# End of the attention stage: order of the last scores, transposes and projections, and the PSUM banks they use

### Which function is being tuned?

```python
xn = _rms_norm(x, g_norm) * (1.0 + scale) + shift
q, k, v = split_heads(xn @ W_qkv)                      # 16 heads of 16
logits = einsum('bhqd,bhkd->bhqk', rms(q), rms(k)) * d ** (-0.5)
o = einsum('bhqk,bhkd->bhqd', softmax(logits), v)
y = o + o @ W_out
scale = max(max(abs(y)) / 127, 1e-8)                   # over all batches
qy = clip(round(y / scale), -127, 127)
...                                                    # w1, gelu, quantise, w2, then the second layer
```

### What does the change do?

The last batch uses banks 0 and 1 for its token transposes, bank 2 for its feature transposes and bank 3 for its projection. On TensorE the last scores (pair 31) and the last two `weigh` are issued before the third batch's weight transposes and projection; that projection now stands between the last batch's token and feature transposes, and two filler matmuls remain of six. On VectorE the maximum and the copy of the third batch's projection move behind the last batch's normalisation.

```diff
+        def token_bank(b, i):
+            return bank(6 + i) if b < B - 1 else bank(i)
+        def feature_bank(b):
+            return bank(6) if b < B - 1 else bank(2)
+        def y_bank(b):
+            return bank(7) if b < B - 1 else bank(3)
...
# VectorE
-            def move_y(b):
+            def max_y(b):
                 dve.wait_ge(y_ready, b + 1)
-                ins = dve.tensor_reduce(ymax[:, b:b + 1], bank(7), ...)
+                ins = dve.tensor_reduce(ymax[:, b:b + 1], y_bank(b), ...)
                 if b == B - 1:
                     step(ins)
                     column_max(ymax[:, :], 0)
+
+            def copy_y(b):
                 dve.tensor_copy(yT[:, :, S * b:S * b + S], ...)
...
+                if b == B - 1:
+                    max_y(B - 2)
                 move_oTn(b)
                 if b + 1 < B:
                     move_o(2 * b + 2)
                 if b == 2:
                     ternary_low(wsyn, 0)
-                if b == 3:
+                if b == B - 1:
+                    copy_y(B - 2)
                     ternary(wsyn, tsyn, 0, slice(0, HID))
                 if b == 1:
                     key_direction()
-                move_y(b)
-                if b + 1 < B:
+                if b != B - 2:
+                    max_y(b)
+                    copy_y(b)
+                if b < B - 2:
                     move_wT(b)
...
                 if b + 1 < B:
                     move_o(2 * b + 3)
+                if b == B - 2:
+                    move_wT(b)
...
# TensorE, tokens_first
                 if b == 0:
                     pe.wait_ge(kT_moved, T)
+                elif b == B - 1:
+                    pe.wait_ge(exp_done, B * PAIRS)
                 else:
                     pe.wait_ge(wT_moved, b)
                     pe.wait_ge(y_moved, b)
...
# TensorE, transpose_w
                 pe.wait_ge(oTn_moved, i + 1)
+                if i == B - 1:
+                    pe.wait_ge(wT_moved, B - 1)
...
# TensorE, the loop
-            for u in range(4, B * PAIRS + 7):
-                if u < B * PAIRS:
-                    scores(u)
-                if u >= 3 and u % 2 == 1 and u // 2 - 1 < 4 * B:
+            for u in range(4, B * PAIRS):
+                scores(u)
+                if u % 2 == 1:
                     weigh(u // 2 - 1)
                 b, d = u // PAIRS - 1, u % PAIRS
                 if b >= 0:
                     if d == 2:
                         tokens_first(b)
                     if d == 4:
-                        if b == B - 1:
-                            keep_warm(4, 0)
                         features_first(b)
-                    if d == 6:
-                        if b == B - 1:
-                            keep_warm(2, 0)
+                    if d == 6 and b < B - 2:
                         project_out(b)
                         transpose_w(b)
+            weigh(4 * B - 1)
+            transpose_w(B - 2)
+            tokens_first(B - 1)
+            project_out(B - 2)
+            features_first(B - 1)
+            keep_warm(2, 4)
+            project_out(B - 1)
+            transpose_w(B - 1)
```

More of the change, by code:

```diff
@@ L1062, in norm_o @@
                     dve.wait_ge(oTn_ready, t // TPB)
-                view = bank(6 + i).rearrange("p (h d) -> p h d", h=HEADS)
+                view = token_bank(t // TPB, i).rearrange("p (h d) -> p h d", h=HEADS)
                 step(dve.reciprocal(rsum[:, i, :], view[:, :, DH]))
@@ L1071, in move_oTn @@
                     dve.wait_ge(y_ready, b)
-                dve.tensor_copy(oTn[:, :], bank(6)).then_inc(oTn_moved, 1)
-            def move_y(b):
+                dve.tensor_copy(oTn[:, :], feature_bank(b)).then_inc(oTn_moved, 1)
+            def max_y(b):
                 dve.wait_ge(y_ready, b + 1)
-                ins = dve.tensor_reduce(ymax[:, b:b + 1], bank(7), AX.X, ALU.max, apply_absolute_value=True)
+                ins = dve.tensor_reduce(ymax[:, b:b + 1], y_bank(b), AX.X, ALU.max, apply_absolute_value=True)
                 if b == B - 1:
@@ L1079, in move_y @@
                     column_max(ymax[:, :], 0)
+            def copy_y(b):
                 dve.tensor_copy(yT[:, :, S * b:S * b + S],
-                                bank(7).rearrange("p (m n) -> p m n", m=KD)).then_inc(y_moved, 1)
+                                y_bank(b).rearrange("p (m n) -> p m n", m=KD)).then_inc(y_moved, 1)
             def column_max(src, n):
@@ L1447, in tokens_first @@
                     for g in range(4):
-                        ins = nc.tensor.transpose(bank(6 + i)[:, P * g:P * g + P],
+                        ins = nc.tensor.transpose(token_bank(b, i)[:, P * g:P * g + P],
                                                   oT[:, g // 2, S * (g % 2) + P * i:S * (g % 2) + P * i + P], ident[:, :])
@@ L1455, in features_first @@
                     for i in range(TPB):
-                        ins = nc.tensor.transpose(bank(6)[:, S * k + P * i:S * k + P * i + P],
+                        ins = nc.tensor.transpose(feature_bank(b)[:, S * k + P * i:S * k + P * i + P],
                                                   otm[:, i, P * k:P * k + P], ident[:, :])
@@ L1464, in project_out @@
                     for k in range(KD):
-                        ins = nc.tensor.matmul(bank(7)[:, S * m:S * m + S], wout[:, k, P * m:P * m + P],
+                        ins = nc.tensor.matmul(y_bank(b)[:, S * m:S * m + S], wout[:, k, P * m:P * m + P],
                                                oTn[:, S * k:S * k + S], start=(k == 0), stop=(k == KD - 1))
```

### What did one profiled run look like?

The page is one execution under the profiler, slowest core; times in us unless marked ns, Lnnn a source line. Parts: engine busy times, 40 slices in busy tenths (PEclk is TensorE's granted clock), DMA queues, the critical chain, the costliest instruction groups (busy, mean ns, idle before and its releaser), DMA issues.

```text
span 227.9 us, 3796 instructions
## 1 busy us (share of the span) xinstructions
PE 190.8 (84%) x1315; PEld 117.4 (52%) x1315; DVE 159.2 (70%) x316; ACT 157.4 (69%) x260; POOL 126.1 (55%) x230
## 2 busy tenths in 40 slices
PE   4999999797879999797987987778769796897990
PEld 2856566542444545452245554333335675676780
DVE  1457897789877777679988968574658586678313
ACT  3186987899748686066959332589999999883430
POOL 7104967829900005607910954576586675877983
PEclk9999999999999999999999999979799999799998
DMA  6899800000000000000000000000000000000112
GB/s 204 298 388 401 282 1 3 0 3 0 3 0 3 0 3 3 0 0 0 3 1 0 0 4 0 0 0 0 0 1 4 0 0 0 4 0 24 46 46 69
DMA packets 6675, 10.23 MB, mean 45 GB/s; under 512 B 640, under 2 KB 5504, under 8 KB 6528
## 3 DMA queue, kind: packets, MB, share of 16 engines
q1 hardware_dynamic: 6656, 9.99, 12.3%
HBM read 8.94 MB, written 1.05 MB: 44 GB/s over the span
## 4 chain that ended last, share of the span: by engine, by line
PE 44%; DVE 28%; ACT 17%; issue 7%; POOL 2%; POOLq 0%; ACTq 0%; DVEq 0%
PE banks L1689 9%; ACT vaug L830 8%; PE banks L1385 6%; PE banks L1433 4%; DVE gmax L1160 4%; PE banks L1465 3%; PE banks L1354 3%; PE banks L1389 3%; DVE early L1176 2%; ACT stacks L820 2%; PE banks L1417 2%; PE banks L1648 2%; DVE s L1001 2%; PE banks L1401 2%; ACT probs L839 2%
## 5 line engine op out<-in xcount | busy, mean ns | idle before, releaser
L717 ACT ACTIVATE probs<-banks,nbound 128x1024 f32<-128x1024 f32 x32 | 34.2, 1122 | 9.9 <-PE banks L1417 9.6
L830 ACT ACTIVATE vaug<-stacks,nt 128x1024 bf16<-128x1024 f32 (+1 forms) x32 | 33.2, 1049 | 1.7 <-POOL nt L567 1.7
L1689 PE MATMUL banks<-wfin,probs 128*128 128x256 f32 x128 | 31.2, 399 | 0.4 <-ACT probs L839 0.3
L1689 PEld LDWEIGHTS banks<-wfin,probs 128*128 128x128 f32 x128 | 24.8, 199 | 4.7 <-ACT probs L839 1.0
L1354 PE MATMUL banks<-ident_h 128*128 128x512 f16 x79 | 24.7, 448 | 2.9 <-DVE ident_h L931 2.9
L567 POOL TENSOR_SCALAR nt<-signs,plan,ntb 128x1 f32<-128x1 f32 x24 | 13.2, 552 | 9.3 <-ACT vaug L830 9.1
L1433 PE MATMUL banks<-probs,vaug 128*32 128x256 f32 x256 | 17.1, 385 | 0.2 <-ACT probs L717 0.2
L1385 PE MATMUL banks<-wqkv,xnT 128*128 128x512 f32 x32 | 16.0, 623 | 0.0
L1232 DVE SCALAR_TENSOR_TENSOR w1s<-stacks,tpos 128x1024 f32<-128x1024 f32 x8 | 10.2, 1276 | 7.3 <-POOL tpos L576 7.3
L1354 PEld LDWEIGHTS banks<-ident_h 128*128 128x128 f16 x79 | 8.5, 116 | 12.2 <-issue 5.6
L1417 PE MATMUL banks<-stacks 64*128 64x256 f16 x128 | 12.6, 274 | 2.6 <-ACT probs L717 1.4
(11 more groups left out here) (215 smaller groups left out, 493.8 us busy)
## 6 DMA issues: line engine op xcount, KB each, us to landing
row<-in_rows SPq DMA_DIRECT2D x1, 1536.0 KB, 10.5
xs<-in_x SPq DMA_DIRECT2D x4, 256.0 KB, 6.5
w1s<-in_w SPq DMA_DIRECT2D x1, 1024.0 KB, 12.8
w2s<-in_w SPq DMA_DIRECT2D x1, 1024.0 KB, 9.8
wsyn<-in_wsyn_t SPq DMA_DIRECT2D x1, 1024.0 KB, 11.3
wfin<-in_wout_t SPq DMA_DIRECT2D x1, 1024.0 KB, 13.7
out_x<-late SPq DMA_DIRECT2D x8, 128.0 KB, 1.7
wqkv<-in_w_qkv SPq DMA_DIRECT2D x1, 768.0 KB, 5.7
```

Of the source, the lines that this page charges most:

```text
L717: nc.scalar.activation(probs[:, u % 4, :], pairs[u % 2][:, :], ACT.Exp, bias=nbound[:, 0:1], scale=DH ** -0.5 / QK_SCALE ** 2).then_inc(ex ...
L830: nc.scalar.activation(junk[:, len(counts) % 8, COLUMNS[i]], zp[:, t, COLUMNS[i]], ACT.Sign, bias=at, accum_out=signs[:, t, i:i + 1]).then ...
L1689: ins = nc.tensor.matmul(out_bank(t), hT[:, t % 2, P * f:P * f + P], tfin[:, f, :], start=False, stop=(f == FT - 1))
```

### How long did it take before?

| | before |
|---|---|
| time, median of 3 runs | 229.57 us (228.28 to 230.41) |
| time of the profiled execution | 229.69 us |
| its span in the profile | 227.9 us |
| PE busy, of the span | 190.8 us (84%) |
| DVE busy | 159.2 us (70%) |
| ACT busy | 157.4 us (69%) |
| POOL busy | 126.1 us (55%) |
| chain that ended last | PE 44%, DVE 28%, ACT 17%, issue 7% |

### Faster or slower?

Change in run time: -0.56%.

| | before | changed |
|---|---|---|
| time, median of 20 runs each | 229.56 us (227.34 to 230.41) | 227.97 us (226.15 to 229.24) |
| ratio | | 0.9944, 95% interval 0.9918 to 0.9970 |
| time of the profiled execution | 229.69 us | 226.77 us |
| its span | 227.9 us | 224.9 us |

A forecast was written before the change was run, and what follows sets the result against it. The prediction took the attention stage's closing serial chain, with TensorE held up by issue order, as the bound; 1.59 us won less 0.85 given back is 0.74, about 0.7 of 229.6, so 228.9 us, range 227.8 to 230.2.

The forecast's parts named there:

- Earlier last exponential: End of the attention stage, ScalarE: the last exponential can begin at 87.89 instead of 89.48, 1.59 us earlier.
- the end of the exponential two before: ScalarE, attention stage: the exponential that the last scores need was put as ending near 86.8 us.
- Cost of the projection in its new place: Third batch's projection between the last batch's token and feature transposes, with its maximum on VectorE: gives back 0.85 us.
- the moved copies of y and of the transposed weights: End of the attention stage: these copies fit in gaps or under the last projection; no cost priced.
- Sum: End of the last projection: 1.59 less 0.85 is 0.74 us gained, reaching the kernel's end as about 0.7 us.
- The separate banks give nothing by themselves.: Last batch's banks: they remove waits the new order would otherwise need, with no gain of their own.
- The rival of a lower clock: TensorE's last chain: clock drops from 2.4 to 1.2 GHz, doubling five us, about 233; slower by over 1%: 0.04.

### Why the prediction came out right, and where its terms were off

**The cause.** The last batch's path ran through TensorE's issue order. Before, the last pair's scores stood behind the third batch's projection and weight transposes; what they needed had been ready since about 86.7 us into the span, when the exponential two before theirs ended, yet they were issued at 89.03. With scores and last products ahead of that projection, the last exponential ends 1.71 us earlier, and the projection, now between the last batch's two transposes, gives back 0.67. The quantisation scale that opens the feed-forward layer comes 1.03 us earlier, and the kernel takes 0.9944 of its time, which is 1.29 us less (0.69 to 1.88); the medians are 227.97 and 229.56 us. With only TensorE's order put back, banks and VectorE's order left new, the scale came 15.48 us after the start of the scores of pair 29, from which all distances here are taken, against 15.50 before and 14.47 in the changed kernel, and the median was 229.46: the order is the gain.

The Trainium skill, page "TensorE: Matmul & The Clock Gate", section "Step-by-step: what each phase is for", says that only weight loads are pulled ahead, and that matmuls stay in program order. The trace agrees: the scores waited 2.4 us with their inputs ready, behind a projection that nothing needed yet.

**Earlier last exponential.** The prediction had 1.59 us, from the end of the row before it (87.89) to its start (89.48). Measured: 1.71 at its end, 1.70 at its start. Of two exponentials without a wait between them the second starts 1.02 us after the first (84.53 and 85.55 in the kernel before), though the row of one is 1.11 long: a successor can start about 0.1 before its neighbour's row ends. The mechanism was right and the term was small by 0.1. The prediction also put the end of the exponential two before at 86.8, where the trace has 86.65; nothing in its sum hangs on that.

**Cost of the projection in its new place.** This term, the third batch's projection between the last batch's two transposes, was mis-sized most: predicted 0.85, measured 0.67. The prediction took about 2.8 to 2.9 us from token transposes to feature transposes, by adding about 1.0 and 1.9 for the two pieces of work; their rows (1.09 and 1.89) overlap what follows, and the distances from start to start are 0.93 and 1.73, together 2.66, which is 0.57 over the 2.09 of before. The maximum on VectorE ahead of the features' copy costs another 0.10. With four of that projection's eight matmuls left out, the distance fell back to 2.09 us and the scale came 0.68 earlier; with it done twice, the scale came 1.72 later and the median was 230.37 us. TensorE sets 0.57 of the 0.67. That the moved copies of y and of the transposed weights cost nothing held too: the normalisation starts as long after the token transposes as before (0.69 and 0.70 us), and the copy of y lies under the last projection.

**Sum.** Predicted 0.74 us, measured 1.03 in the stage: 1.70 at the token transposes less 0.67. The whole time moved by 1.29, and its interval holds both. The median of 227.97 us was 0.2 above the low end of the predicted range of 227.8 to 230.2; the stage's 1.03 accounts for only 0.3 of the 0.9 that it lies under the predicted 228.9. The 0.26 between stage and whole isn't explained and lies well within what the times resolve: the same unchanged kernel ran between 227.3 and 230.4 us, and the two traces are already 2.2 us apart at 11 us, before any changed code. Behind the stage the two traces agree to 0.06 us in sum, but not in detail: one group of sixteen matmuls in the second layer took 5.33 us in one and 6.57 in the other, with the granted clock at half for a shorter or longer part of it.

**"The separate banks give nothing by themselves."** Held, and only half of the story, as the prediction also said that they remove waits that the new order needs gone. With the last scores and products ahead in the old banks, these started as early as in the changed kernel, but the token transposes then waited for a projection and three VectorE passes, and the kernel took 230.88 us against 229.53 of the kernel before beside it, a ratio of 1.0091 (1.0031 to 1.0151). In the changed kernel the last batch takes over the banks of the scores, which are free once the last exponential has ended. The Trainium skill, page "PSUM — Partial Sum Buffer", section "Terms", calls TensorE's write and VectorE's access to the same bank and the same quarter of its partitions at once an error; the waits rule that out in every kernel here, and no run shows it.

**The rival of a lower clock.** It did not happen in the changed kernel: the granted clock is 1.00 throughout the stage, with idle times of 0.75, 0.26 and 0.51 us and two fillers. The prediction's own figures, five us doubled on top of 228.9, give 234 for it rather than its 233. It was a live danger all the same: in the kernel with the old banks, with waits of 1.58 and 1.00 us in nearly the same stage, the granted clock fell to 0.50 (1.2 GHz) and the last projection took 2.84 us instead of 1.99.

**Moving only half of it.** With only the last scores ahead of the projection and the last products behind it, the exponential ended 1.71 us earlier and the stage gained 0.15. Not foreseen by the prediction, but it follows from the same reading: the projection that had held up the last scores then held up the last products.

### What carries over to other kernels?

At the end of an interleaved loop, look for the engine whose queue holds the last item's work behind an earlier item's that nobody is waiting for. Move all of the last item's links ahead of it, find the earlier item a place where the last one's chain waits for another engine, and charge only what it exceeds that wait by: here a wait of 1.16 us (2.09 less the 0.93 of the token transposes) and 1.73 us of work. Before crediting the move, ask which buffers tie the two items together. And measure a change of one microsecond inside the trace, from a common row, when whole runs of the same kernel differ by three.

### What did the runs show of the hardware?

The granted clock fell to 1.2 GHz (0.50 from 96.5 to 99.5) in the kernel with the new order in the old banks, after waits of 1.58 and 1.00 us on either side of the token transposes, and was back at 0.98 in the stretch from 99.5. In the kernel with TensorE's order put back, waits of 0.81 and 0.99 us around the same transposes left it at 1.00. The lower level cost 0.85 us on the last projection (2.84 against 1.99) and 0.47 on two fillers (1.06 against 0.59).
